# Four moves in the order of a fused post-norm layer on 8 cores: transposed query, y transposition, key mixes, z

## The chip, the cores and the metric

The kernel runs on 8 cores of one Trainium2 chip. Each core does two of the 16 sequences by itself; nothing is exchanged. A time is the device time of the slowest core in microseconds (us). In the profile PE is TensorE (matmuls, PEld its weight loads), DVE is VectorE, ACT is ScalarE, POOL is GpSimd, and SP is SyncE, whose queue issues nearly all DMAs. Each engine takes its instructions in the order of the program and waits on semaphores.

## The reference, cut to what matters

```python
# x: (16, 1024, 512) f32; per core 2 sequences = 2048 rows
q, k, v = split(x @ Wqkv.T + bqkv)
q, k = rope(rmsnorm(q, gq)), rope(rmsnorm(k, gk))       # 16 heads of 32
qf, kf = relu(q), relu(k)
vk  = einsum('bhlp,bhld->bhpd', [v, 1], kf)             # sum over the whole sequence
res = einsum('bhpd,bhld->bhlp', vk, qf)
attn = res[..., :-1] / (res[..., -1:] + 1e-6)
y = layernorm(x + rmsnorm(attn @ Wout.T + bout, gout))
y_prev = y shifted by one row                            # token shift
xr = mu_r * y + (1 - mu_r) * y_prev;  xk = mu_k * y + (1 - mu_k) * y_prev
z = sigmoid(xr @ W_r.T) * (relu(xk @ W_k.T)**2 @ W_v.T)
out = layernorm(y + z)
```

## The kernel before

A core's 2048 rows are 16 tiles of 128 rows. Products run in float32r with each operand cut into a rounded high part and a low part (the rest); `product` adds hi*hi, hi*lo and lo*hi, so a 128x512x512 product is 12 matmuls of 512 columns. ACT rounds the high part, DVE or POOL subtracts to get the low part, and TensorE waits for the low part.

The order of each engine is written out by hand, in slots s = 0 to 32. Slots 0 to 15 project tile s into q, k, v. After eight tiles (one sequence) the sum vk is folded into the output weights: `fold_product`, `fold_high` on ACT, `fold_low` on DVE, in slot 9 (TB + 1) for sequence 0 and in slot 16 (MIX_START) for sequence 1. Attention tile n = s - 9 follows in slots 9 to 24: DVE scales the query (`q_scale`), TensorE transposes it into psum_t (`q_transposes`), ACT and DVE cut it (`q_high` L753, `q_low` L1054), and `o_product` (L504) multiplies it by the folded weights onto a bias that ACT put into PSUM first (`o_bias` L680). Tile m = s - 10 is normalised to y by `y_write` (L805).

Then y changes its layout through memory. `y_transpose(s - 12)` (L1075) turns 32x32 blocks on DVE into the single buffer y_blocks; SP sends them out (`y_leave` L311, four DMAs, waits for the transposition) and fetches them back as feature-major tiles (`y_return` L321, four DMAs, waits for the sends of its tile). In slot 16, SP's order is: `y_leave(4)`, then, of block 1, `y_return(2)` and `y_return(3)`:

```python
if within(s - Y_LAG, TILES) is not None:
    y_leave(s - Y_LAG)
if s == MIX_START:
    for t in range(BT):
        y_return(BT + t)
```

From slot 16 on, the second half works on blocks b = 0 to 7 of two tiles, two slots to a block ("first", "second"). ACT multiplies the shifted y by 1 - mu (`before_part` L758, waits for both tiles of the block), DVE adds mu * y (`mixed` L1083), ACT rounds two chunks at a time (`mixed_high` L773: 0 and 1 the key mixes, 2 and 3 the receptance mixes), DVE or POOL makes the low part (`mixed_low`). TensorE runs `key_product(b, 0)` and `(b, 1)`, `receptance_product` and `value_product` for the two tiles. `key_act(b, i)` (L784) on ACT squares and rounds the keys, `key_low(b, i)` (L1108) on DVE follows. z is gated, added to y, its statistics are taken on DVE, POOL makes scale and shift, `z_write` (L810) on ACT writes it, and SP stores it. In slot 17 ACT's order is `q_high(8)`, the four key parts `before_part(1, 0)` to `(1, 3)`, `o_bias(8)`; TensorE's is `q_transposes(8)`, `value_product(0)`, `receptance_product(1)`, `o_product(8)`, `value_product(1)`, and slot 18 begins with `q_transposes(9)` and `key_product(1)`.

From block 5 on no attention tile is left (`key_mix_ahead`), and the key parts and mixes of the next block are made in the first slot of a block.

Of the kernel before, what the change touches and what calls it, by code (L numbers as in the profile page):

```python
# [38 lines left out]
Y_LAG = ATTN_LAG + 3  # L39
# [12 lines left out]
def postnorm_layer(nc, x, x_T, w_kqv, b_kqv, g_kq, w_out, b_out, g_out, w_ffn, mu_rk,  # L52
# [9 lines left out]
    TB = L // P  # L62
# [47 lines left out]
    with ctx:  # L110
# [521 lines left out]
        def _(act):  # L632
# [115 lines left out]
            def fold_high(seq, c):  # L748
                act.wait_ge(t_n, KC * seq + c + 1)
                need(act, t_o, TB * seq)  # L750
                nc.scalar.activation(fold_hi[:, c], fold_banks[seq][c][:, :], ACT.Copy).then_inc(a_n, 1)
# [58 lines left out]
            def z_write(t):  # L810
                act.wait_ge(p_zh, t + 1)
                need(act, stored[t % 2], 16 * (t // 2))
                normalised(1, z_out[:, t % 2, :], z[:, t % 2, :], t, a_zo)
# [21 lines left out]
            for s in range(1, MIX_START):  # L835
                n, m = attn_tile(s), tail_tile(s)
                v_take(s - 1)
                if s >= 2:
                    v_bias(s)
                if 2 <= s + 1 < TILES:  # L840
                    x_high(s + 1)
                if m is not None:
                    o_squares(m)
                if s == 1:
                    k_bias(2)
                k_features(s - 1)
                if s >= 2:
                    k_squares(s)
                if s == LAST:

                    o_bias(n)
                    q_high(n)
                    for c in (0, 1):
                        mix_w_high(rec_hi, rec_stage, rec_in, a_rec, c)
                    v_take(s)
                    k_features(s)
                    y_write(m)
                    q_squares(s)
                    take_kv(1)
                    sums_diag(1)  # L860
                    break
                if s == TB + 1:
                    take_transposes(0)
                    take_sums(0)
                    q_squares(s)
                    for c in range(KC):
                        fold_high(0, c)
                if s > 1:
                    k_bias(s + 1)
                if n is not None:  # L870
                    o_bias(n)
                if s >= 2 and s != TB + 1:
                    q_squares(s)
                if n is not None:
                    q_high(n)
                q_bias(s + 1)
                if 2 <= s < 2 + KC:
                    mix_w_high(key_hi, key_stage, key_in, a_key, s - 2)
                if m is not None:
                    y_write(m)  # L880
                if s == TB:
                    take_kv(0)
                    sums_diag(0)
            for s in range(MIX_START, SLOTS - 1):
                n, m = attn_tile(s), tail_tile(s)
                b, second = mix_slot(s)
                if s == MIX_START:
                    take_transposes(1)
                    q_high(n)
                    o_squares(m)  # L890
                    mixed_high(0, 0)
                    take_sums(1)
                    o_bias(n)
                    mixed_high(0, 1)
                    for c in (2, 3):
                        mix_w_high(rec_hi, rec_stage, rec_in, a_rec, c)
                    mixed_high(0, 2)
                    mixed_high(0, 3)
                    o_squares(n)
                    for c in range(KC):  # L900
                        fold_high(1, c)
                    for c in range(KC):
                        mix_w_high(val_hi, val_stage, val_in, a_val, c)
                    y_write(m)
                    key_act(0, 0)
                    key_act(0, 1)
                    gate_of(0)
                elif not second:
                    if n is not None:
                        q_high(n)  # L910
                        o_bias(n)
                    if not key_mix_ahead(b):
                        mixed_high(b, 2)
                        mixed_high(b, 3)
                    key_act(b, 0)
                    z_write(BT * b - 2)
                    key_act(b, 1)
                    if n is not None:
                        o_squares(n)
                    if key_mix_ahead(b + 1):  # L920
                        for i in range(KC):
                            before_part(b + 1, i)
                    if attn_tile(s + 1) is None:
                        if m is not None:
                            y_write(m)
                        z_write(BT * b - 1)
                    gate_of(BT * b)
                else:
                    if n is not None:
                        q_high(n)  # L930
                    if b + 1 < BLOCKS and not key_mix_ahead(b + 1):
                        for i in range(KC):
                            before_part(b + 1, i)
                    if n is not None:

                        if b > 0:
                            y_write(m - 1)
                        o_bias(n)
                        if b > 0:
                            z_write(BT * b - 1)  # L940
                    if b + 1 < BLOCKS:
                        mixed_high(b + 1, 0)
                        for i in range(KC, KC + 2):
                            before_part(b + 1, i)
                        mixed_high(b + 1, 1)
                        for i in range(KC + 2, 2 * KC):
                            before_part(b + 1, i)
                    gate_of(BT * b + 1)
                    if key_mix_ahead(b + 1):
                        mixed_high(b + 1, 2)  # L950
                        mixed_high(b + 1, 3)
                    if n is not None:
                        o_squares(n)
                    if m is not None:
                        y_write(m)
                    if b == BLOCKS - 1:
                        z_write(BT * b)
# [9 lines left out]
        def _(dve):  # L967
# [103 lines left out]
            def h_stats(n):  # L1071
                dve.wait_ge(p_h, n + 1)
                row_stats(0, h_sum[:, n % 2, :], n, d_st, d_mv)
# [98 lines left out]
            for s in range(1, MIX_START):  # L1172
                n, m = attn_tile(s), tail_tile(s)
                if s >= Y_LAG:
                    y_transpose(s - Y_LAG)
                if m is not None:
                    q_denominator(n + 1)
                if 3 <= s + 1 < TILES:
                    x_low(s + 1)
                if m is not None:  # L1180
                    o_norm(m)
                k_gain(s)
                k_parts(s)
                if s == LAST:

                    q_scale(n + 1)
                    h_stats(m)
                    q_low(n)
                    for c in (0, 1):
                        mix_w_low(rec_hi, rec_lo, rec_stage, a_rec, d_rec, c)  # L1190
                    q_gain(s)
                    q_parts(s)
                    break
                if s == TB + 1:
                    q_denominator(0)
                    q_scale(0)
                    fold_low(0)
                if m is not None:
                    q_scale(n + 1)
                    h_stats(m)  # L1200
                q_gain(s)
                if n is not None:
                    q_low(n)
                if s == TB + 1:
                    q_denominator(1)
                    q_scale(1)
                if 2 <= s < 2 + KC:
                    mix_w_low(key_hi, key_lo, key_stage, a_key, d_key, s - 2)
                q_parts(s)
            for s in range(MIX_START, SLOTS):  # L1210
                n, m = attn_tile(s), tail_tile(s)
                b, second = mix_slot(s)
                if s == MIX_START:
# [8 lines left out]
                    h_stats(m)  # L1222
                    for c in (2, 3):
                        mix_w_low(rec_hi, rec_lo, rec_stage, a_rec, d_rec, c)
                    y_transpose(s - Y_LAG)
                    fold_low(1)
                    q_denominator(n + 1)
                    q_scale(n + 1)
                    for i in range(PAIRS):
                        key_low(0, i)  # L1230
                        for c in (2 * i, 2 * i + 1):
                            mix_w_low(val_hi, val_lo, val_stage, a_val, d_val, c)
                elif b == BLOCKS:
                    last_stats()
                    last_write()
# [282 lines left out]
```

## Time and profile before

| | us |
|---|---|
| runs shown, median of 3 (lowest to highest) | 356.71 (356.61 to 356.78) |
| the profiled execution's own time | 356.95 |
| its span on the slowest core, core 5 | 355.2 (cores 352.4 to 355.2) |
| busy: PE, DVE, ACT, POOL | 341.9, 271.8, 227.0, 174.2 |
| granted TensorE clock, core 5, mean | 0.996 |

All rows are of core 5. A timeline row gives an instruction's start from the begin of the span, its length, engine, line, operation, output and inputs with the shape, and in brackets how long the engine had stood idle before it and what ended that. Instructions of one kind that follow each other stand in one row (x4). Matmuls overlap, so their lengths (0.39) are longer than their distance (0.23).

### The profile page before, as it was taken

To read this page: it belongs to the slowest core of one execution; us is meant where nothing else is said; L and a number is where in the kernel's file an instruction comes from. 1 tells how busy PE (TensorE), PEld (TensorE's weight loads), DVE (VectorE), ACT (ScalarE), POOL (GpSimd) and SP (SyncE) were. 2 spreads that over 40 slices of the span, in tenths; PEclk is the share of its full clock that TensorE was granted. 3 is DMA by queue.
4 is the path that set the end of the run, shared out by engine and by line. 5 is a ranking of instruction groups with operands and counts; after the bars stand their busy time and mean duration, and the time that the engine had idled before them with its cause. 6 is when DMAs were issued, how large, how long until landed. Compare 5 with 4: busy or idle time off the path is not lost.

```text
span 355.2 us, 6463 instructions; the slowest of 8 cores (352.4 to 355.2 us)
## 1 busy us (share of the span) xinstructions
PE 341.9 (96%) x2167; PEld 283.1 (80%) x2167; DVE 271.8 (77%) x472; ACT 227.0 (64%) x463; POOL 174.2 (49%) x279
## 2 busy tenths in 40 slices
PE   8999999999999999999999999999999999989992
PEld 6787888888678888888777798898988989878872
DVE  3668765555889788886889999999999576584735
ACT  4766656567665566655779667577677775565641
POOL 2026754544316676557655358284583675132411
PEclk9999999999999999999999999999999999999998
DMA  7996000111102222136514143441434323332011
GB/s 167 326 309 206 31 32 30 31 30 61 59 1 61 59 62 57 33 80 116 173 53 77 43 76 89 115 109 37 111 93 108 87 72 88 90 85 68 31 47 72
DMA packets 54947, 30.84 MB, mean 87 GB/s; under 512 B 35585, under 2 KB 44417, under 8 KB 54914
## 3 DMA queue, kind: packets, MB, share of 16 engines
q1 hardware_dynamic: 54770, 30.29, 31.8%
q8 instruction: 17, 0.28, 0.3%
q14 instruction: 16, 0.13, 0.1%
q10 hardware_dynamic: 144, 0.13, 0.1%
HBM read 22.03 MB, written 8.39 MB: 86 GB/s over the span
## 4 chain that ended last, share of the span: by engine, by line
PE 40%; DVE 26%; issue 14%; POOL 5%; SPq 5%; DMA 5%; ACT 3%; DVEq 0%; POOLq 0%; ACTq 0%
DVE area L1099 4%; DMA y_mid<-y_blocks 4%; PE psum_v L414 4%; DVE stats L1067 4%; PE psum_v L416 3%; PE psum_v L417 3%; PE psum_q L414 3%; PE psum_q L416 3%; PE psum_k L414 3%; PE psum_k L416 3%; PE psum_q L417 3%; PE psum_k L417 3%; SPq L333 3%; DVE q_prod L1031 2%; DVE area_r L1111 2%
## 5 line engine op out<-in xcount | busy, mean ns | idle before, releaser
L1290 POOL TENSOR_TENSOR area<-area 128x256 f32<-128x256 f32 x32 | 24.1, 774 | 48.4 <-DVE area L1001 48.4
L1347 POOL TENSOR_SCALAR var_eps<-mean_var 128x1 f32<-128x1 f32 x31 | 10.9, 351 | 65.5 <-DVE mean_var L1069 64.8
L414 PE MATMUL psum_q<-wa_hi,key_hi 128*128 128x256 f32 x128 | 36.9, 288 | 2.1 <-DVE wa_lo L1106 2.1
L414 PE MATMUL psum_v<-wa_hi,area_r 128*128 128x512 f32 (+1 forms) x92 | 36.7, 398 | 0.0
L417 PE MATMUL psum_q<-wa_hi,key_lo 128*128 128x256 f32 x128 | 36.2, 283 | 0.0
L416 PE MATMUL psum_q<-wa_lo,key_hi 128*128 128x256 f32 x128 | 36.2, 283 | 0.0
L416 PE MATMUL psum_v<-wa_lo,area_r 128*128 128x512 f32 (+1 forms) x92 | 35.5, 386 | 0.0
L417 PE MATMUL psum_v<-wa_hi,area_r 128*128 128x512 f32 (+1 forms) x92 | 35.5, 386 | 0.0
L1384 POOL TENSOR_TENSOR wa_lo<-area,wa_hi 128x512 fp32r<-128x512 f32 x16 | 23.1, 1465 | 20.1 <-ACT wa_hi L782 20.1
L770 ACT ACTIVATE area<-area,mu_rest 128x256 f32<-128x256 f32 x56 | 24.5, 500 | 10.6 <-DMA area<-y_mid 10.6
L1290 POOL TENSOR_TENSOR q_ring<-area 128x256 f32<-128x256 f32 x32 | 24.1, 774 | 14.5 <-DVE area L1001 14.5
L1099 DVE SCALAR_TENSOR_TENSOR area<-area,mu 128x256 f32<-128x256 f32 x64 | 26.2, 472 | 3.1 <-ACT area L770 3.1
L1342 POOL TENSOR_TENSOR h_sum<-h_sum,x_res 128x512 f32<-128x512 f32 x16 | 23.0, 1437 | 10.9 <-DVE h_sum L1062 10.9
L782 ACT ACTIVATE wa_hi<-area 128x512 fp32r<-128x512 f32 x32 | 19.6, 624 | 12.4 <-DVE area L1099 12.4
L414 PEld LDWEIGHTS psum_q<-wa_hi,key_hi 128*128 128x128 f32 x128 | 24.5, 191 | 3.4 <-issue 2.3
L414 PE MATMUL psum_o<-fold_hi,qT_hi 128*128 128x512 f32 x64 | 25.7, 401 | 0.7 <-DVE qT_lo L1056 0.7
L414 PE MATMUL psum_k<-wa_hi,area_r 128*128 128x512 f32 x64 | 25.2, 394 | 0.6 <-DVE wa_lo L971 0.6
L414 PE MATMUL psum_q<-wa_hi,area_r 128*128 128x512 f32 x64 | 25.3, 395 | 0.0
L416 PE MATMUL psum_o<-fold_lo,qT_hi 128*128 128x512 f32 x64 | 25.0, 390 | 0.0
L416 PE MATMUL psum_k<-wa_lo,wa_hi 128*128 128x512 f32 x64 | 25.0, 390 | 0.0
L417 PE MATMUL psum_o<-fold_hi,qT_lo 128*128 128x512 f32 x64 | 24.9, 390 | 0.0
L414 PE MATMUL psum_k<-wa_hi 128*128 128x512 f32 x64 | 24.9, 390 | 0.0
(188 smaller groups left out, 1038.1 us busy)
## 6 DMA issues: line engine op xcount, KB each, us to landing
area<-x_T SPq DMA_DIRECT2D x16, 256.0 KB, 2.7
x_res<-x SPq DMA_DIRECT2D x16, 256.0 KB, 3.5
y_mid<-y_blocks SPq DMA_DIRECT2D x64, 64.0 KB
area<-y_mid SPq DMA_DIRECT2D x64, 64.0 KB, 2.8
out<-area SPq DMA_DIRECT2D x15, 256.0 KB, 2.8
y<-w_kqv SPq DMA_DIRECT2D x8, 256.0 KB, 6.9
y<-w_ffn SPq DMA_DIRECT2D x6, 256.0 KB, 8.1
q_ring<-w_kqv SPq DMA_DIRECT2D x4, 256.0 KB, 8.2
```

Of the source, the lines that this page charges most:

```text
L333: sp.dma_start(yT[:, b % 2, :, first:first + SQ_SIDE], y_mid[t, g].rearrange("j f (c t) -> (j f) c t", t=SQ_SIDE)).then_inc(y_back[b % 2], 16)
L414: nc.tensor.matmul(psum, lhs_hi(c), rhs_hi(c), start=(c == 0 and not onto), stop=False, skip_group_check=onto)
L416: nc.tensor.matmul(psum, lhs_hi(c), rhs_lo(c), start=False, stop=False, skip_group_check=onto)
L417: last = nc.tensor.matmul(psum, lhs_lo(c), rhs_hi(c), start=False, stop=(c == KC - 1), skip_group_check=onto)
L770: nc.scalar.activation((mix_k, mix_r)[i // KC][:, c], yT[:, b % 2, c, 0:BLK], ACT.Copy, scale=mu_rest[:, 1 - i // KC, c:c + 1]).then_inc(a ...
L782: nc.scalar.activation(hi[:, c:c + 2], mix[:, c:c + 2], ACT.Copy).then_inc(a_m, 1)
L1067: nc.vector.bn_stats(stats[:, place, 0, :], src).then_inc(stats_done, 1)
L1099: nc.vector.scalar_tensor_tensor(out=mix, in0=y_part, scalar=mu[:, 1 - i // KC, c:c + 1], in1=rest, op0=ALU.mult, op1=ALU.add).then_inc(d_ ...
L1290: last = nc.gpsimd.tensor_tensor(parts[0][:, :, side], parts[1][:, :, side], parts[2][:, :, 1 - side], ALU.add)
L1342: nc.gpsimd.tensor_tensor(h_sum[:, n % 2, :], h_sum[:, n % 2, :], x_res[:, n % 2, :], ALU.add) \
L1347: nc.gpsimd.tensor_scalar(var_eps[:, place, n:n + 1], mean_var[:, place, n, 1:2], LN_EPS, None, ALU.add).then_inc(eps_added, 1)
L1384: nc.gpsimd.tensor_tensor(xr_lo[:, c], mix_r[:, c], f32(xr_hi[:, c]), ALU.subtract).then_inc(p_ml, 1)
```

## The change

Slot 9: ACT's `q_high(0)` moves from behind `o_bias` and ahead of `q_bias` to the end of the folds, ahead of `k_bias` and `o_bias`; on DVE `q_low(0)` moves ahead of `q_gain(9)`. Slot 16: DVE's `y_transpose(4)` moves from ahead of `fold_low(1)` to the end of the slot, behind the last `key_low(0, 1)` and the low parts of the value weights. Blocks 4 to 6, for the block after them: `mixed_high(b + 1, 0)` and `(b + 1, 1)` move from the second slot of the block to its first, around `z_write` and ahead of `gate_of`. Block 7: `z_write(12)` moves behind `key_act(7, 1)`. No instruction is added or taken away.

```diff
--- before.py
+++ after.py
@@ -865,13 +865,14 @@
                     q_squares(s)
                     for c in range(KC):
                         fold_high(0, c)
+                    q_high(n)
                 if s > 1:
                     k_bias(s + 1)
                 if n is not None:
                     o_bias(n)
                 if s >= 2 and s != TB + 1:
                     q_squares(s)
-                if n is not None:
+                if n is not None and s != TB + 1:
                     q_high(n)
                 q_bias(s + 1)
                 if 2 <= s < 2 + KC:
@@ -913,8 +914,11 @@
                         mixed_high(b, 2)
                         mixed_high(b, 3)
                     key_act(b, 0)
-                    z_write(BT * b - 2)
+                    if b < BLOCKS - 1:
+                        z_write(BT * b - 2)
                     key_act(b, 1)
+                    if b == BLOCKS - 1:
+                        z_write(BT * b - 2)
                     if n is not None:
                         o_squares(n)
                     if key_mix_ahead(b + 1):
@@ -923,7 +927,11 @@
                     if attn_tile(s + 1) is None:
                         if m is not None:
                             y_write(m)
+                        if b + 1 < BLOCKS:
+                            mixed_high(b + 1, 0)
                         z_write(BT * b - 1)
+                        if b + 1 < BLOCKS:
+                            mixed_high(b + 1, 1)
                     gate_of(BT * b)
                 else:
                     if n is not None:
@@ -939,10 +947,12 @@
                         if b > 0:
                             z_write(BT * b - 1)
                     if b + 1 < BLOCKS:
-                        mixed_high(b + 1, 0)
+                        if n is not None:
+                            mixed_high(b + 1, 0)
                         for i in range(KC, KC + 2):
                             before_part(b + 1, i)
-                        mixed_high(b + 1, 1)
+                        if n is not None:
+                            mixed_high(b + 1, 1)
                         for i in range(KC + 2, 2 * KC):
                             before_part(b + 1, i)
                     gate_of(BT * b + 1)
@@ -1198,8 +1208,10 @@
                 if m is not None:
                     q_scale(n + 1)
                     h_stats(m)
+                if s == TB + 1:
+                    q_low(n)
                 q_gain(s)
-                if n is not None:
+                if n is not None and s != TB + 1:
                     q_low(n)
                 if s == TB + 1:
                     q_denominator(1)
@@ -1222,7 +1234,6 @@
                     h_stats(m)
                     for c in (2, 3):
                         mix_w_low(rec_hi, rec_lo, rec_stage, a_rec, d_rec, c)
-                    y_transpose(s - Y_LAG)
                     fold_low(1)
                     q_denominator(n + 1)
                     q_scale(n + 1)
@@ -1230,6 +1241,7 @@
                         key_low(0, i)
                         for c in (2 * i, 2 * i + 1):
                             mix_w_low(val_hi, val_lo, val_stage, a_val, d_val, c)
+                    y_transpose(s - Y_LAG)
                 elif b == BLOCKS:
                     last_stats()
                     last_write()
```

## Rows read from the trace of the kernel before

**Rows 1.** Section 1 of the page: busy time, share of the span, instructions.
```profile
PE 341.9 (96%) x2167; PEld 283.1 (80%) x2167; DVE 271.8 (77%) x472; ACT 227.0 (64%) x463; POOL 174.2 (49%) x279
```

**Rows 2.** Timeline of ACT and PE, first fold: start, length, engine, line, operation, [idle before].
```profile
97.39 0.60 ACT L751 ACTIVATE fold_hi<-psum_q 128x512 fp32r<-128x512 f32 x1 [0.26 <-PE psum_q L492]
99.87 0.58 ACT L756 ACTIVATE qT_hi<-psum_t 128x512 fp32r<-128x512 f32 x1
...
100.16 0.39 PE L417 MATMUL psum_v<-wa_hi,area_r 128*128 128x512 f32 x1
101.22 0.50 PE L414 MATMUL psum_o<-fold_hi,qT_hi 128*128 128x512 f32 x1 [0.68 <-DVE qT_lo L1056]
```

**Rows 3.** Timeline of SP, ACT, DVE and PE in slots 16 and 17; then L333's landing.
```profile
187.25 2.25 SPq L315 DMA_DIRECT2D y_mid<-y_blocks  x4
189.63 5.16 SPq L333 DMA_DIRECT2D area<-y_mid  x8
...
191.64 0.62 ACT L793 ACTIVATE area<-area 128x512 f32<-128x512 f32 x1
197.46 1.71 ACT L770 ACTIVATE area<-area,mu_rest 128x256 f32<-128x256 f32 x4 [2.56 <-DMA area<-y_mid]
199.07 0.58 ACT L653 ACTIVATE psum_o<-bias_o 128x512 f32<-128x512 f32 x1
...
186.52 0.70 DVE L1079 STREAM_TRANSPOSE y_blocks<-y 128x512 f32<-128x512 f32 x1
192.36 0.69 DVE L1111 TENSOR_TENSOR area_r<-area,area_r 128x512 fp32r<-128x512 f32 x1
195.98 0.74 DVE L1062 SCALAR_TENSOR_TENSOR h_sum<-psum_o,rms,gain_o 128x512 f32<-128x512 f32 x1
...
199.80 0.47 PE L414 MATMUL psum_o<-fold_hi,qT_hi 128*128 128x512 f32 x1
...
DMA to landing us min/median/max: 2.3/2.8/4.2
```

**Rows 4.** Timeline of PE at the start; then a window behind the last matmul (PEclk: third from the right).
```profile
2.38 0.63 PE L552 MATMUL psum_o<-ones_r 128*128 128x512 f32 x1
7.07 0.73 PE L561 MATMUL psum_t<-ones_r 128*128 128x512 f32 x2
...
352.00:353.00 1.00, 0.00 (x0) 0.00 (x0) 0.34 (x1) 0.48 (x1) 0.00 (x0) 0.52 0.00 0
```

**Rows 5.** Timeline of ACT and PE around the key mixes of blocks 6 and 7.
```profile
325.68 1.71 ACT L770 ACTIVATE area<-area,mu_rest 128x256 f32<-128x256 f32 x4 [2.26 <-DMA area<-y_mid]
327.29 0.81 ACT L802 ACTIVATE area<-area,shift,inv_std 128x512 f32<-128x512 f32 x1
...
328.48 0.62 ACT L782 ACTIVATE wa_hi<-area 128x512 fp32r<-128x512 f32 x1
...
312.29 0.36 PE L414 MATMUL psum_q<-wa_hi,key_hi 128*128 128x256 f32 x1 [1.30 <-DVE wa_lo L1106]
...
329.97 0.35 PE L414 MATMUL psum_q<-wa_hi,key_hi 128*128 128x256 f32 x1 [0.24 <-DVE wa_lo L1106]
```

**Rows 6.** Timeline of ACT, DVE and PE, block 7 and the end.
```profile
338.03 0.82 ACT L802 ACTIVATE area<-area,shift,inv_std 128x512 f32<-128x512 f32 x1 [2.37 <-POOL shift L1355]
338.75 0.58 ACT L788 ACTIVATE area<-psum_q 128x512 f32<-128x512 f32 x1
...
340.62 0.69 DVE L1111 TENSOR_TENSOR area_r<-area,area_r 128x512 fp32r<-128x512 f32 x1 [3.73 <-ACT area L793]
...
349.43 0.41 DVE L1136 TENSOR_TENSOR area<-psum_v,area 128x256 f32<-128x256 f32 x1
...
336.33 0.40 PE L414 MATMUL psum_k<-wa_hi 128*128 128x512 f32 x1
...
341.37 0.50 PE L414 MATMUL psum_kv<-wa_hi,area_r 128*128 128x512 f32 x1 [0.76 <-DVE area_r L1111]
...
348.33 0.28 PE L417 MATMUL psum_v<-wa_hi,area_r 128*128 128x256 f32 x1
```

## The prediction

> **What bounds the kernel now.** I read the page's busy table first: TensorE is busy 96% of the span [rows 1], so on most stretches only time in which TensorE stands still can be won or lost. The list of what TensorE waits for came next, and then the timeline of every engine around each wait. Past the start there are four places: the first fold, where o_product(0) waits 0.68 us for the low half of the transposed query [rows 2]; the second fold, where value_product(0) waits for weights; the key products of blocks 6 and 7, which wait for mixed_low; and value_product(14), which waits for key_low(7, 1). The four edits aim at one place each. I then asked of each moved step which queue stands behind it. That gave the largest term, on SP's queue.
>
> All clock times below are of the execution on record, core 5: span 355.2, its own time 356.95, so 1.75 lie outside the span. The median of the runs shown is 356.71. I work out a change in the span and put it on the median.
>
> **Query ahead of biases (slot 9).** ACT runs the last fold_high at 97.39, then k_bias, o_bias and only then q_high, at 99.87 to 100.45; q_low and o_product follow, and TensorE, free at 100.16 + 0.23 = 100.39, begins at 101.22 [rows 2]. After the change q_high follows the last fold_high at 97.9. Its transposes are issued behind the last fold matrix product, which that fold_high also needed, so they are in within a few tenths. q_high takes 0.58, and q_low with the hand-over to TensorE 101.22 - 100.45 = 0.77: done near 99.3. o_bias stays where it was, because k_bias ahead of it waits for VectorE's fold_low, not for q_high; it ends by 99.95, since q_high started behind it at 99.87. So all inputs are there before 100.39, and the wait goes: 101.22 - 100.39 = 0.83. q_gain, behind q_low now, is late by that one operation, but both are done near 100, ahead of the 101.2 at which VectorE has had both so far, so nothing behind them is late. Bounds 0 and 0.83; I take **-0.8**. TensorE has no wait from there to the second fold, so nothing gives it back.
>
> **y_transpose(4) last in slot 16.** VectorE has it at 186.52, for 0.70; the slot's last operation ends where o_norm starts now, at 195.98 [rows 3]. What it frees: the operations behind it may come up to 0.6 earlier. But key_low(0, 0), which leads to the value product, starts at 192.36, and the squares it reads leave ACT only at 191.64 + 0.62 = 192.26 [rows 3]. Bounds of the gain 0 and 0.6; I take 0, because of that row.
>
> What it delays: y_transpose(4) releases y_leave(4) on SP. SP takes its instructions in order, and behind y_leave(4) in slot 16 stand y_return(2) and y_return(3): eight DMAs that bring the two tiles of block 1. The rows show exactly this hand-over: transposition done at 187.22, y_leave(4) from 187.25, the eight returns from 189.63, and ACT, idle for 2.56 us for that DMA, begins before_part(1, 0) at 197.46. That is 10.21 us after y_leave(4) began, and this time is ACT's wait already. With the transposition at 195.98, done at 196.68, y_leave(4) begins at 196.71 and before_part(1, 0) at 206.92: 9.46 us later.
>
> Who waits behind it: ACT is in order too. o_bias(8) stands behind the four before_parts, at 199.07 now, and at 206.92 + 1.61 = 208.53 then; it takes 0.58, and o_product(8) on TensorE needs it. Now o_product(8) starts at 199.80 [rows 3], with the bias just in; then about 209.2. On TensorE's queue value_product(1), the transposes and key_product(1) stand behind it, so nothing can run ahead: **+9.4** of standing still. The other users of the late tiles are mixed(1, .), mixed_high(1, .) and mixed_low(1, .), which key_product(1) needs. TensorE comes to it 24 matmuls of 0.23 after 209.2, near 214.7, so they have 7.8 us from 206.92. Four parts of 0.43 (1.71 for four [rows 3]), two more and some eight operations of 0.6 to 0.7 between them, partly beside each other on two engines, are an estimated 5 to 6 us. So no second wait follows. From there TensorE runs without gaps until the tail, so the delay is kept. SP's later transfers (x_res, y_leave(5), the returns for block 2) are behind the same returns or behind VectorE, which is late by less than TensorE, so they don't become late. Bounds of this term: the delay less the 0.6 that the DVE may win, 8.8; and with the landing of a return 1.4 us slower (4.2 instead of the median 2.8 us from issue to landing [rows 3]), 10.8.
>
> **The clock behind that stall.** TensorE would stand still for 9.4 us. The trace has no such stall inside, but both ends of it: after the last matmul (ended 348.6 [rows 6]) the granted clock is 0.52 in the window 352 to 353, so it fell to 1.2 GHz with less than 4 us of standing still [rows 4]. And the first matmuls of the kernel, which also come from standing still, are 0.426 us apart (4.69 us from 2.38 to 7.07, 11 matmuls of 512 columns [rows 4]), where the same form later takes 0.23. On this core 13 run so, counting the two ahead of them. The same again behind the stall costs 13 x 0.197 = 2.6 at most; 0 at least, if the clock held. I take **+2.0**, nearer to the row, and under it because a stretch at half rate need not find the same work each time.
> The Trainium skill, "TensorE: Matmul & The Clock Gate", Part 1, states the rule: an idle array drops to half rate and is let up again only once it has been at work. The trace agrees at both ends; by that rule the term is not zero, and by the view that the clock holds in mid-kernel the time would be 2.0 lower, which is a rival below.
>
> **Key mixes ahead of z (blocks 5 to 7).** ACT begins before_part(7, 0) at 325.68, behind a DMA. Four parts later, at 327.29, comes z_write, then gate, and mixed_high(7, 0) only at 328.48 [rows 5]; mixed_low and key_product(7, .) at 329.97 wait for it. Afterwards mixed_high takes z_write's place: 328.48 - 327.29 = 1.19 earlier; its input, the second of VectorE's four mixes, is in by about then, as a part takes 0.43 and a mix comes right behind its part. Block 6 has the same pattern and TensorE waits 1.30 there, so about 1.2 is won there first. The two don't add: before_part(7, 0) is tied to a chain of DMAs (leave, land, return, store on SP), not to TensorE, so block 7 starts at 325.68 whatever block 6 won; block 6's gain only lets TensorE arrive early enough to use block 7's. For block 5 TensorE doesn't wait. z_write and gate get late by one or two ACT operations of 0.6; gated, which needs the gate, stands behind mixed_low on VectorE and hides it; without that cover it would be 0.6. Bounds 0 and 1.3; I take **-1.2**.
>
> **z behind keys (block 7).** ACT stands idle 2.37 us until 338.03, because z_write(12) waits for POOL's shift, with key_act(7, 1) queued behind it at 338.75; key_low(7, 1) follows at 340.62 and TensorE's value product at 341.37, after 0.76 of waiting [rows 6]. Yet the key products end near 336.5, as receptance_product(14) starts at 336.33. With z_write behind, key_low(7, 1) comes at about 336.5 + 1.87 = 338.4, 2.2 earlier on top of the 1.2: TensorE's 0.76 goes. VectorE's last stage hangs on key_low(7, 1) as well (z_residual(13) and its statistics are queued behind it, then z_write(13), gate(14), gated(14)). The last half-tile product starts at 349.43, 0.8 after TensorE's last matmul ended, so VectorE is late by up to 0.8 there, and that goes too: 0.76 + 0.8 = 1.6. Bounds 0.76 and 2.2; I take **-1.6**. z_write(12) is then late by 0.1 to 0.5, hidden by gated(14), which waits for TensorE.
>
> **The sum.** -0.8 + 9.4 + 2.0 - 1.2 - 1.6 = +7.8 us; the span becomes 363.0 and the median 356.71 + 7.8 = **364.5 us**.
>
> **Rivals.**
> *The delay isn't felt; the three gains come.* 356.71 - 3.6 = 353.1. For it: the edit takes 0.7 us out of a stretch in which VectorE hardly pauses. Against: it needs 9.5 us of reserve between the landing and its first reader, and ACT's 2.56 us of idleness for this very DMA show that there is none [rows 3]. 0.08.
> *The stall comes, the clock holds* (or is won back at once): 362.5. For: no row shows a fall with work still to come. Against: the fall at the end [rows 4]. 0.20.
> *The tail gives nothing* (the end hangs on z's stores or POOL): 364.5 + 2.8 = 367.3. 0.08.
> *Half a stall*: the delay shrinks because the late DMAs find the queues empty, or block 1 wins time back: about 359.5. For: landings go down to 2.3 us [rows 3]. Against: that wins 0.4, and the rest of the 10.21 is the issue of twelve DMAs one after another. 0.08.
> The forecast itself: 0.56. Faster by over 0.2% (0.7 us, about what a measurement of this kernel can tell from no change) is only the first rival, with 0.08; no difference has 0.02; slower 0.90. The range goes from 360.0, below the clock rival and its bound of 8.8, to 367.5, the case without the tail's gain; the unfelt delay and part of the half stall stay outside. The forecast's own range is 363 to 366.
>
> **What would show it.** In the profile after: SP begins y_leave(4) near 195.9 (0.8 of the first edit taken off), ACT waits for the y DMA some 12 us ahead of before_part(1, 0), not 2.56; TensorE has one wait of about 9 us, named ACT's o_bias, ahead of o_product; the granted clock falls there, and matmuls of 512 columns stand 0.43 apart for 2 to 6 us. The wait of o_product(0) is gone; key_product(7, .) starts 1.2 earlier after before_part(7, 0); value_product(14) doesn't wait. If TensorE shows no wait of over 3 us in slot 17, the main step is wrong; if it does and its matmuls keep 0.23, the clock's term is.

## The result and the profile after

After the change the kernel takes 363.25 us (median of 5 runs, 362.94 to 363.45) against 356.78 for the kernel before beside it: a ratio of 1.0177 with an interval of 1.0156 to 1.0197, so about 6.3 us slower. The forecast was 364.5. Ratios and intervals, here and below, use only the executions in which no die ran at a lowered clock; in the last set of experiments that leaves three or four per kernel. The profiled execution has a span of 361.5 on its slowest core, core 0 (359.4 to 361.5 over the cores).

The page after, sections 1 and 2, to be held against [rows 1]:

```profile
PE 342.8 (95%) x2167; PEld 285.2 (79%) x2167; DVE 271.5 (75%) x472; ACT 228.2 (63%) x463; POOL 172.9 (48%) x279
...
PE   7999999999999999999999099999999999999993
...
PEclk9999999999999999999999869999999999999997
```

Counts and busy times hardly move. What is new is one empty slice of TensorE, near 199 to 208 us; in it and in the slice behind it the granted clock is lower. The stall is one row in TensorE's list of waits (total, times, longest, in us):

```profile
PE psum_o L414 <- ACT psum_o L653: 9.5, 1, 9.5
```

And this is the chain that leads to it, slots 16 and 17 of the timeline after (core 0), in the order of [rows 3]:

```profile
195.12 0.70 DVE L1089 STREAM_TRANSPOSE y_blocks<-y 128x512 f32<-128x512 f32 x1
...
195.85 2.18 SPq L315 DMA_DIRECT2D y_mid<-y_blocks  x4
198.16 5.27 SPq L333 DMA_DIRECT2D area<-y_mid  x8
...
206.19 1.71 ACT L770 ACTIVATE area<-area,mu_rest 128x256 f32<-128x256 f32 x4 [12.15 <-DMA area<-y_mid]
207.80 0.58 ACT L653 ACTIVATE psum_o<-bias_o 128x512 f32<-128x512 f32 x1
...
198.68 0.39 PE L417 MATMUL psum_k<-wa_hi,wa_lo 128*128 128x512 f32 x1
208.52 0.77 PE L414 MATMUL psum_o<-fold_hi,qT_hi 128*128 128x512 f32 x1 [9.45 <-ACT psum_o L653]
```

The transposition stands 8.6 us later than in [rows 3]. SP starts y_leave(4) the moment it is done, the eight returns of block 1 follow in SP's order, ACT waits 12.15 us for them where it waited 2.56, and the bias for o_product(8), queued behind, comes last.

To see where all the time goes, I cut the span at the same instructions in both traces and took the median over the eight cores of each distance. "lead" is how far the transposition of tile 12 starts on VectorE ahead of key_product(5) on TensorE; its use comes below.

| stretch, us | before | after | difference |
|---|---|---|---|
| last kv matmul of slot 2 to o_product(0) | 68.97 | 68.12 | -0.85 |
| to value_product(0) | 92.70 | 92.58 | -0.12 |
| to o_product(8) | 6.05 | 15.33 | +9.28 |
| to key_product(1) | 5.81 | 8.16 | +2.35 |
| to key_product(5) | 88.46 | 88.46 | 0 |
| to key_product(6) | 17.38 | 16.66 | -0.72 |
| to key_product(7) | 17.81 | 16.66 | -1.15 |
| to the last matmul | 18.36 | 16.69 | -1.67 |
| to the end of the span | 6.62 | 5.88 | -0.74 |
| lead | 6.26 | 7.82 | +1.56 |

The sum is +6.4, the measured difference. The last four rows, called the tail from here on, give -4.28.

### The profile page after: what moved, and what is told of

Read it like the earlier page. It is cut to its first block, busy times and chain, and to the rows that moved or that the text cites. A ratio compares the mean times of both kernels' runs of the same rounds, so it can differ in the third digit from the quotient of the medians.

```text
span 361.5 us, 6463 instructions; the slowest of 8 cores (359.4 to 361.5 us)
## 1 busy us (share of the span) xinstructions
PE 342.8 (95%) x2167; PEld 285.2 (79%) x2167; DVE 271.5 (75%) x472; ACT 228.2 (63%) x463; POOL 172.9 (48%) x279
## 4 chain that ended last, share of the span: by engine, by line
PE 75%; issue 9%; DVE 5%; POOL 4%; ACT 3%; DMA 2%; SPq 1%; POOLq 0%; DVEq 0%; ACTq 0%
PE psum_q L417 7%; PE psum_q L414 7%; PE psum_q L416 7%; PE psum_k L416 6%; PE psum_k L414 6%; PE psum_k L417 6%; PE psum_v L414 5%; PE psum_v L416 5%; PE psum_v L417 5%; PE psum_o L414 4%; PE psum_o L416 4%; PE psum_o L417 4%; PE psum_t L501 2%; PE psum_kv L414 2%; PE psum_kv L417 2%
## 5 line engine op out<-in xcount | busy, mean ns | idle before, releaser
L1359 POOL TENSOR_SCALAR var_eps<-mean_var 128x1 f32<-128x1 f32 x31 | 9.6, 309 | 63.4 <-DVE mean_var L1079 62.4
L414 PE MATMUL psum_o<-fold_hi,qT_hi 128*128 128x512 f32 x64 | 26.6, 415 | 9.5 <-ACT psum_o L653 9.5
L416 PE MATMUL psum_o<-fold_lo,qT_hi 128*128 128x512 f32 x64 | 25.9, 405 | 0.0
L417 PE MATMUL psum_o<-fold_hi,qT_lo 128*128 128x512 f32 x64 | 25.9, 404 | 0.0
L414 PE MATMUL psum_q<-wa_hi,area_r 128*128 128x512 f32 x64 | 25.3, 395 | 0.0
L417 PE MATMUL psum_q<-wa_hi,area_r 128*128 128x512 f32 x64 | 24.9, 390 | 0.0
L416 PE MATMUL psum_k<-wa_lo,area_r 128*128 128x512 f32 x64 | 24.9, 389 | 0.0
```

What stands on the lines that cost most here:

```text
L414: nc.tensor.matmul(psum, lhs_hi(c), rhs_hi(c), start=(c == 0 and not onto), stop=False, skip_group_check=onto)
L416: nc.tensor.matmul(psum, lhs_hi(c), rhs_lo(c), start=False, stop=False, skip_group_check=onto)
L417: last = nc.tensor.matmul(psum, lhs_lo(c), rhs_hi(c), start=False, stop=(c == KC - 1), skip_group_check=onto)
L1359: nc.gpsimd.tensor_scalar(var_eps[:, place, n:n + 1], mean_var[:, place, n, 1:2], LN_EPS, None, ALU.add).then_inc(eps_added, 1)
```

## Experiments

In the profiled executions below the same cuts are used; a ratio is always to the kernel before on the same chip.

**Edit 2 in and out.** Without the late transposition (edits 1, 3 and 4):

```diff
                     for c in (2, 3):
                         mix_w_low(rec_hi, rec_lo, rec_stage, a_rec, d_rec, c)
+                    y_transpose(s - Y_LAG)
                     fold_low(1)
...
-                    y_transpose(s - Y_LAG)
```

> The changed kernel with the y transposition put back to its old place; the other three edits stay. Both theories: no stall in slot 17, no fall of the clock, o_product(0) without a wait (0.9 us). They differ in the tail, from key_product(5) to the end of the span, which took 60.2 us before and 55.9 in the changed kernel (medians of the cores). Theory A (a lead: while TensorE stood still, VectorE, ACT and the y transfers got some 1.4 us ahead of it, and that lead removed the rest of the tail's waits): edits 3 and 4 alone give what the prediction said, the tail 57.4, in all 356.8 - 0.9 - 2.8 = 353.1 us. Theory B (the two tail edits are worth more than predicted): tail 55.9, in all 351.6 us.

Measured: 354.36 against 358.34, ratio 0.9889 (0.9872 to 0.9906). The stall and the fall of the clock are gone, and the tail is 57.81, near theory A's 57.4 and not theory B's 55.9. And the kernel before with that move alone:

```diff
-                    y_transpose(s - Y_LAG)
                     fold_low(1)
...
+                    y_transpose(s - Y_LAG)
```

> The kernel before with the move of the y transposition alone. Both theories: a stall of 9.3 us ahead of o_product(8) and 2.3 us of slow matmuls behind it. Theory A (lead): the tail shrinks although neither tail edit is there; the waits of key_product(6) and (7) get shorter, tail 57 to 59 instead of 60.2, in all 356.8 + 11.6 - 1.5 to 3 = 365.4 to 366.9 us. Theory B (edits worth more): tail 60.2, in all 368.4 us.

Measured: 368.48 against 358.34, ratio 1.0288 (1.0270 to 1.0305). The move makes the stall by itself; the other three edits together are a gain of 4.0 us. But the parts hide something: by the ratios +10.3 and -4.0 make the +6.3, while the first stretches of the move alone cost 15.43 - 6.05 + 8.06 - 5.81 = 11.6. Its tail, without any tail edit, is 59.41 against 60.17 before: under theory B's 60.2, but over the 57 to 59 that theory A expected, and its time (1.0288 x 356.8 = 367.1) lies between the two as well. Something is won behind the stall, less than forecast for this kernel.

**Is it SP's order?** On the kernel after, the returns of block 1 are put ahead of y_leave(4); the transposition stays late.

```diff
-                if within(s - Y_LAG, TILES) is not None:
-                    y_leave(s - Y_LAG)
                 if s == MIX_START:
                     for t in range(BT):
                         y_return(BT + t)
+                if within(s - Y_LAG, TILES) is not None:
+                    y_leave(s - Y_LAG)
```

> The changed kernel with one more edit on SP: in slot 16 the returns of tiles 2 and 3 stand ahead of the leaving of tile 4. If the stall comes from SP's order (the prediction's step): ACT's wait of 12.15 us for the y DMA goes, TensorE doesn't wait for o_bias(8), the clock holds, 363.25 - 9.3 - 2.35 = 351.6 us, or 353.1 if the tail loses the lead that the stall gave (theory A). Rival (the late transposition itself holds up VectorE or ACT in slot 17): the stall stays, 363 us.

Measured: 354.80, ratio 0.9918 (0.9892 to 0.9945), or 353.9 us where the kernel before takes 356.8: nearer the 353.1 of theory A than 351.6. Its timeline (core 5):

```profile
195.51 0.70 DVE L1089 STREAM_TRANSPOSE y_blocks<-y 128x512 f32<-128x512 f32 x1
...
196.24 2.32 SPq L315 DMA_DIRECT2D y_mid<-y_blocks  x4
...
194.31 1.70 ACT L770 ACTIVATE area<-area,mu_rest 128x256 f32<-128x256 f32 x4
196.88 0.60 ACT L653 ACTIVATE psum_o<-bias_o 128x512 f32<-128x512 f32 x1 [0.86 <-DVE h_sum L1072]
...
199.05 0.39 PE L417 MATMUL psum_k<-wa_hi,wa_lo 128*128 128x512 f32 x1
199.28 0.39 PE L414 MATMUL psum_o<-fold_hi,qT_hi 128*128 128x512 f32 x1
```

The transposition and y_leave(4) are as late as after the change, yet block 1's parts come before them and o_product(8) follows the matmul ahead of it in 0.23. So the transposition itself makes no stall: the 9.3 us are eight transfers that stood in SP's queue behind one that waited, and didn't need it. What the late transposition costs by itself is about 1 us of the tail (58.77 here, 57.81 without it).

**The clock.** On the kernel after, 40 matmuls of 512 columns into a bank that is free there, ahead of o_product(8):

```diff
+                    if b == 0:
+                        pe.wait_ge(a_u, PAIRS)
+                        for _ in range(40):
+                            nc.tensor.matmul(psum_u[0][:, :], ones_r[:, 0:P], ones_r[:, :], start=True, stop=True)
                     if n is not None:
                         o_product(n)
```

> The changed kernel with 40 more matmuls of 512 columns ahead of o_product(8), into a bank that nothing uses then: TensorE is busy during its wait. If the slow matmuls behind the stall are the clock's doing: o_product(8) begins at the same time (within 0.3), its matmuls are 0.23 apart, key_product(1) follows it after 5.8 us instead of 8.2, in all 360.9 us. Rival (something else slows the first matmuls behind the stall, such as weight loads or the late bias): they stay 0.43 apart, 363 us or more.

Measured: 362.76 against 358.34, ratio 1.0120 (1.0098 to 1.0141), or 361.1 us where the kernel before takes 356.8: near the 360.9 expected and 2.0 us under the kernel after. o_product(8) came 0.4 later than there, a little more than the 0.3 allowed for. First the kernel after, core 0, TensorE behind the stall:

```profile
209.09 0.63 PE L416 MATMUL psum_o<-fold_lo,qT_hi 128*128 128x512 f32 x1
209.51 0.63 PE L417 MATMUL psum_o<-fold_hi,qT_lo 128*128 128x512 f32 x1
...
214.60 0.40 PE L417 MATMUL psum_v<-wa_hi,area_r 128*128 128x512 f32 x1
214.84 0.39 PE L414 MATMUL psum_v<-wa_hi,area_r 128*128 128x512 f32 x1
```

then the same place with TensorE kept busy (core 6):

```profile
199.38 9.27 PE L630 MATMUL psum_q<-ones_r 128*128 128x512 f32 x40
209.34 0.47 PE L414 MATMUL psum_o<-fold_hi,qT_hi 128*128 128x512 f32 x1 [0.69 <-ACT psum_o L657]
209.65 0.40 PE L416 MATMUL psum_o<-fold_lo,qT_hi 128*128 128x512 f32 x1
209.88 0.39 PE L417 MATMUL psum_o<-fold_hi,qT_lo 128*128 128x512 f32 x1
```

After the stall matmuls start 0.43 apart until 214.60, after the filled wait 0.23 apart from the second on. The stretch from o_product(8) to key_product(1) goes from 8.16 to 5.89, with 5.81 before: all but 0.08 of the 2.35 goes when TensorE is kept busy, and the granted clock, which falls to 0.50 there after the change (last section), then stays at 1.00. So this is the clock.

**What shortens the tail?** The tail lost 4.28 after the change, but only 60.17 - 57.81 = 2.36 without the late transposition (a second profile of that kernel: 3.34). Theory: while TensorE stands still, VectorE, ACT and the y transfers get ahead of it, and the lead takes up the tail's waits. Rival: the late transposition, or the tail edits, are worth more than costed. So I left the transposition in its old place and made TensorE alone late, at full clock, with the same 40 matmuls on the kernel without edit 2:

> The kernel of the first experiment (edits 1, 3 and 4) with 40 more matmuls of 512 columns ahead of o_product(8): TensorE alone is late by 9.1 us there, at full clock; the y transposition and all other orders stay. If a lead of the other engines over TensorE is what empties the tail (theory A): y_transpose(12) comes 7.7 us ahead of key_product(5) as in the changed kernel, not 5.8, no waits in the tail, 55.9 us from key_product(5) to the end instead of 57.8; in all 9.1 - 1.9 = 7.2 us over the first experiment, 2.0% of the time. Rival (the later transposition itself, by what it takes out of VectorE's slot 16, is what empties the tail): the tail stays at 57.8, 9.1 us over the first experiment.

Measured: 360.29 against 356.68, ratio 1.0102 (1.0088 to 1.0115). By the ratios that is 7.6 us over the first experiment, near the 7.2 of theory A and not the rival's 9.1; against a repeat of that experiment (below, with a wide interval) it is 8.3, between the two. The traces are clearer. The tail is 55.97, as after (55.89), with no late transposition in it. On seven of eight cores neither key_product(6) nor (7) waits; in the two profiles of the first experiment that is so on four of sixteen cores. Tile 12's transposition and key_product(5): before (core 5), then after (core 0), then with TensorE alone late (core 1):

```profile
287.75 0.70 DVE L1079 STREAM_TRANSPOSE y_blocks<-y 128x512 f32<-128x512 f32 x1
...
294.17 0.28 PE L414 MATMUL psum_q<-wa_hi,key_hi 128*128 128x256 f32 x1
```

```profile
297.88 0.70 DVE L1089 STREAM_TRANSPOSE y_blocks<-y 128x512 f32<-128x512 f32 x1
...
305.69 0.28 PE L414 MATMUL psum_q<-wa_hi,key_hi 128*128 128x256 f32 x1
```

```profile
198.76 9.27 PE L630 MATMUL psum_q<-ones_r 128*128 128x512 f32 x40
...
207.87 0.39 PE L414 MATMUL psum_o<-fold_hi,qT_hi 128*128 128x512 f32 x1
...
294.31 0.70 DVE L1093 STREAM_TRANSPOSE y_blocks<-y 128x512 f32<-128x512 f32 x1
...
302.13 0.28 PE L414 MATMUL psum_q<-wa_hi,key_hi 128*128 128x256 f32 x1
```

The leads are 6.4, 7.8 and 7.8 us. Over all kernels with edits 1, 3 and 4 the tail goes with the lead (medians of eight cores):

| kernel | lead | tail |
|---|---|---|
| returns first, transposition late | 5.38 | 58.77 |
| returns first, transposition early | 5.78 | 57.81 |
| without edit 2 (two profiles) | 5.81, 6.18 | 57.81, 56.83 |
| the same, stores on ACT (two profiles) | 6.23, 6.45 | 56.38, 56.28 |
| after, TensorE filled | 7.71 | 55.89 |
| after | 7.82 | 55.89 |
| without edit 2, TensorE alone late | 7.82 | 55.97 |

So a lead over TensorE shortens the tail; both rivals would have left this tail at the 56.8 to 57.8 of the first experiment. The table is one of medians. Core by core the lead of this one transposition doesn't fix the tail: 7.82 goes with 56.93 on core 1 of the last kernel, and 5.90 with 55.87 on a core of the repeat. Which engine's lead does it, VectorE's, ACT's or that of the transfers, was not tested apart.

**The two tail edits.** Without edits 2 and 4 (key mixes, and the first edit), and the kernel before with edit 4 alone:

```diff
                     key_act(b, 0)
-                    if b < BLOCKS - 1:
-                        z_write(BT * b - 2)
+                    z_write(BT * b - 2)
                     key_act(b, 1)
-                    if b == BLOCKS - 1:
-                        z_write(BT * b - 2)
```

> Edits 1 and 3 alone. If the prediction's split holds (edit 3 worth 1.2, edit 4 worth 1.6): value_product(14) waits 0.76 us again, the tail is 57.8 + 1.6 = 59.4 us, the ratio to the kernel before 0.994. If edit 3 gives more: the tail is under 59 us; if it gives nothing by itself: 60.2 us.

Measured: ratio 0.9933 (0.9921 to 0.9945), -2.4 us, close to the 0.994 expected; with 0.97 of it from the first edit (table above), the key mixes are worth some 1.4. value_product(14) waits again, 0.7 on core 0. But the median tail of its trace is 57.97, under the 59.4 expected, which would make the key mixes worth 2.2. Its cores run from 57.0 to 60.3, the time goes by the slowest core, and two profiles of one kernel differed by 1.0 above, so I go by the ratio.

> Edit 4 alone on the kernel before. By the prediction's split: value_product(14) doesn't wait, the last half product on VectorE follows TensorE's last matmul without the 0.8 us of lateness, from key_product(7) to the end 25.0 - 1.6 = 23.4 us, ratio 0.9955. If edit 4's gain needs edit 3's: under 1 us, ratio over 0.997.

Measured: ratio 0.9959 (0.9944 to 0.9974), -1.5 us; in its trace key_product(7) to the end goes from 24.98 to 23.13, 1.85 where 1.6 was forecast. So by the ratios each edit is worth about what was forecast for it (1.2 and 1.6), to within some 0.5.

**A better version.** If block 7's key mixes still wait for a chain of DMAs on SP, moving z's stores off SP should help. On the kernel without edit 2, ACT stores tiles 7 to 9:

```diff
-                if t is not None and t < LAST:
+                if t is not None and t < LAST and t not in (7, 8, 9):
                     store_z(t)
...
                     gate_of(BT * b)
+                    for t in (BT * b - 2, BT * b - 1):
+                        if t in (7, 8, 9):
+                            act.wait_ge(a_zo, t + 1)
+                            act.dma_start(out[t * P:(t + 1) * P, :], z_out[:, t % 2, :]).then_inc(stored[t % 2], 16)
```

> The kernel of the first experiment with the stores of z 7, 8 and 9 issued by ACT, behind the gate of their slot, and not by SP between the returns of one y tile and the leaving of the next. If SP's queue is what makes the tail late (its chain of leave, land, return, store), each store taken out wins 0.6 us: the y tiles of blocks 6 and 7 land 0.6 to 1.8 us earlier, TensorE's waits of 0.2 and 0.8 us go, tail 57.8 - 1.0 = 56.8, ratio 0.986 against 0.989 of the first experiment. Rival (the landing times or VectorE set it): the tail stays at 57.8, ratio 0.989.

Measured: 352.68 against 356.68, ratio 0.9888 (0.9874 to 0.9903), not the 0.986 hoped for and no other than without the stores moved (0.9889), though its tail is shorter. To part them, both again on one chip, and beside them the returns put first without the late transposition:

> The kernel of the first experiment once more, beside the next two on one chip: ratio 0.989 to the kernel before.

> The kernel with z's stores 7 to 9 on ACT once more, on the same chip as the first. If the stores on SP cost the tail 1 us, as its trace had it (56.4 us from key_product(5) to the end, where the first experiment's had 57.8): ratio 0.003 to 0.004 under that of the first; if the difference of the traces was that of two chips: the same ratio.

> The first experiment's kernel with the returns of tiles 2 and 3 ahead of the leaving of tile 4 on SP. The tiles of block 1 land ahead of 197 us, so the o_bias waits of 0.2 to 0.45 us that three cores of the first experiment showed go: ratio 0.001 lower at most. If the lead falls as in the third experiment (5.4): ratio 0.002 to 0.003 higher.

Measured: 0.9870 (0.9827 to 0.9914), 0.9862 (0.9831 to 0.9893) and 0.9878 (0.9848 to 0.9908). The intervals are wide and overlap; the three aren't told apart. Whether the stores on ACT are worth the 0.5 to 1.4 that the tails show stays open. Settled is that edits 1, 3 and 4 without the moved transposition beat the kernel before, by 1.1 to 1.3% of its time, and so the kernel after as well.

## Why the prediction was right in its main step, and where it missed

- **Query ahead of biases**, -0.8: measured -0.85, and some -0.1 more. The fold after (core 0) beside [rows 2]: q_high is now right behind fold_high, and o_product follows the last fold matmul in 0.22.

```profile
97.27 0.60 ACT L751 ACTIVATE fold_hi<-psum_q 128x512 fp32r<-128x512 f32 x1 [0.26 <-PE psum_q L492]
97.76 0.59 ACT L756 ACTIVATE qT_hi<-psum_t 128x512 fp32r<-128x512 f32 x1
99.22 0.58 ACT L653 ACTIVATE psum_o<-bias_o 128x512 f32<-128x512 f32 x1
...
100.03 0.39 PE L417 MATMUL psum_v<-wa_hi,area_r 128*128 128x512 f32 x1
100.25 0.39 PE L414 MATMUL psum_o<-fold_hi,qT_hi 128*128 128x512 f32 x1
```

- **The transposition**, +9.4: measured +9.28. y_leave(4) was forecast near 195.9 and came at 195.85, ACT's wait of some 12 was 12.15, TensorE's of about 9 was 9.45, named ACT's o_bias. The mechanism (SP's order) is shown by the returns put first. key_product(1) had no second wait, as argued. The rivals of the unfelt delay and of half a stall fall. (The 0.4 that faster landings could win, in the latter, should read 0.5, 2.8 less 2.3; nothing hangs on it.)
- **The clock**, +2.0: measured 2.35, from 1.6 to 2.9 over the cores, the highest of them above the 2.6 that was set as the most; the rival that the clock holds falls with the matmuls 0.43 apart. The Trainium skill, "TensorE: Matmul & The Clock Gate", Part 1, has the idle array back at half rate; the trace agrees, with a granted clock of 0.50 (1.2 GHz) from 205 to 214.
- **The tail**, -1.2 - 1.6 = -2.8: measured -4.28. This is the term that was mis-sized, by 1.5 us, and it makes most of the 1.4 by which the forecast of +7.8 was too high against +6.4. The edits were costed about right; the miss is a step elsewhere, "From there TensorE runs without gaps until the tail, so the delay is kept". It treats the stall as a shift of everything by one amount. TensorE does keep its delay, 88.46 from key_product(1) to key_product(5) in both traces. But VectorE wasn't tied to TensorE. From key_product(1) to key_product(2), some 22 us, it stands idle for only 0.45 us before, and for 2.21 after and with TensorE alone late (medians). Before, key_low(3, 0) started 7.7 us behind key_product(3), after 6.5: the next rows are core 5 before, then core 0 after.

```profile
251.71 0.36 PE L414 MATMUL psum_q<-wa_hi,key_hi 128*128 128x256 f32 x1
259.42 1.79 DVE L1111 TENSOR_TENSOR area_r<-area,area_r 128x512 fp32r<-128x512 f32 x1
...
263.24 0.36 PE L414 MATMUL psum_q<-wa_hi,key_hi 128*128 128x256 f32 x1
269.72 1.78 DVE L1121 TENSOR_TENSOR area_r<-area,area_r 128x512 fp32r<-128x512 f32 x1
```

VectorE carried a backlog, the stall let it work part of that off, and no wait of TensorE shows this until block 6. There the backlog comes back as waits for mixed_low: before, 1.30 on core 5 [rows 5] and none on two other cores; after, on no core. For the same reason "block 7 starts at 325.68 whatever block 6 won" was too strict: its DMA chain begins with VectorE's transpositions, and that of tile 15, the last one block 7 needs, started 1.1 us behind key_product(6) before and 1.4 ahead of it after (medians). So both blocks' waits went (-0.72 and -1.15), where the forecast let only one of them count, and the end won 1.67 + 0.74 where 1.6 was forecast. One sign in the forecast failed with it: key_product(7) was to start 1.2 earlier after before_part(7, 0), which was 4.29 before. mixed_high(7, 0) does come 1.2 earlier, 1.61 behind it where it was 2.80, but key_product(7) starts 4.81 behind it, as TensorE itself is the later one now. After (core 0), beside [rows 5] and [rows 6], all without a wait on TensorE; ACT still waits for block 7's DMA, 3.54, but early enough:

```profile
334.20 1.71 ACT L770 ACTIVATE area<-area,mu_rest 128x256 f32<-128x256 f32 x4 [3.54 <-DMA area<-y_mid]
335.81 0.62 ACT L782 ACTIVATE wa_hi<-area 128x512 fp32r<-128x512 f32 x1
...
339.01 0.28 PE L414 MATMUL psum_q<-wa_hi,key_hi 128*128 128x256 f32 x1
...
346.85 0.69 DVE L1121 TENSOR_TENSOR area_r<-area,area_r 128x512 fp32r<-128x512 f32 x1 [2.19 <-ACT area L793]
...
356.02 0.42 DVE L1146 TENSOR_TENSOR area<-psum_v,area 128x256 f32<-128x256 f32 x1
```

The rival that the tail gives nothing falls by the same rows.

## What to carry to other kernels

Follow a moved operation into every in-order queue behind it: one DMA that waits holds all those issued after it, needed or not. A stall of the engine that bounds the kernel is not a plain shift, since engines with a backlog catch up in it, so ask where that backlog is being waited for later and take it off the price. If such a wait can't be avoided, filling it with matmuls that nobody reads kept the clock here, for 2.0 us of the time.

## What was not expected of the hardware

The granted clock didn't fall at one fixed time after TensorE stood still. On core 0 after, the last matmul ahead of the stall ended at 199.07, and the clock fell some 5 us later, between 204 and 205; it was back at 1.00 from 215, some 6 us after the first matmul at 208.52 (the granted clock is the third number from the right):

```profile
203.00:204.00 1.00, 0.00 (x0) 0.00 (x0) 0.00 (x0) 0.00 (x0) 0.00 (x0) 1.00 0.66 102
204.00:205.00 1.00, 0.00 (x0) 0.00 (x0) 0.00 (x0) 0.00 (x0) 0.00 (x0) 0.65 0.38 60
205.00:206.00 1.00, 0.00 (x0) 0.00 (x0) 0.00 (x0) 0.00 (x0) 0.00 (x0) 0.50 1.03 181
...
213.00:214.00 1.00, 1.00 (x4) 0.81 (x3) 1.00 (x4) 0.00 (x0) 0.00 (x0) 0.50 0.27 77
...
215.00:216.00 1.00, 1.00 (x6) 0.80 (x6) 0.67 (x3) 0.41 (x1) 0.78 (x2) 1.00 0.60 134
```

On core 2 the last matmul ended at 198.70 and the clock fell some 2 us later:

```profile
199.00:200.00 1.00, 0.00 (x0) 0.00 (x0) 0.25 (x1) 0.00 (x0) 0.00 (x0) 1.00 0.60 129
200.00:201.00 1.00, 0.00 (x0) 0.00 (x0) 0.00 (x0) 0.00 (x0) 0.00 (x0) 0.88 0.66 104
201.00:202.00 1.00, 0.00 (x0) 0.00 (x0) 0.00 (x0) 0.00 (x0) 0.00 (x0) 0.50 0.61 95
```

Over the eight cores of this execution the fall came 2.1 to 5.3 us after the last matmul, and the way back 3.1 to 6.0 us after the next one. The price follows the way back, core by core: 1.6 us at 3.1 and 2.9 at 6.0. Behind the kernel's last matmul the clock fell after 2.2 to 5.1 us on the cores of the kernel before. The forecast's "less than 4 us of standing still" is what core 5 showed there.
